# Third layer of a four-layer graph network: DMA transposes, splits further ahead, and long feature-major scans

## What was changed

- Transposes: TensorE's transposes and ScalarE's copies of them are gone. SyncE issues one `dma_start_transpose` for each group (128 x 1536 bf16, from SBUF to SBUF), which waits until the matmuls of the group two before are done. PSUM now has four places for `y`, and a group's matmuls wait for the same place's product of the group before.
- Splits: each pair of groups is split one pair further ahead; the gathers are 5 of 14 steps further ahead, 4 columns in a step.
- Products: `prod` has six places instead of four; in odd groups ScalarE takes two tiles instead of one, so VectorE has 5 products in two groups instead of 6. ScalarE's relu takes two tiles at once.
- Scans: the 32 scans of 56 elements that spread the destination rows become four of 448 (8 features laid end to end, with a mask whose first column is zero, and the carry put into the first element of each feature), and so do the 32 that sum by destination. ScalarE turns the rows to feature by feature and back (`turn_dst`, `place_dst`, `turn_rows`), and two DMAs a chunk load the eightfold mask from DRAM, where it is stored once. The source indices' tile serves as the space and is loaded again after the layer.

```diff
-TAKES = 5
+TAKES = 4
+AHEAD = 5
...
-        prod = prod_f[:, 0:4 * 768].rearrange("p (b w) -> p b w", b=4)
+        prod = prod_f[:, 0:6 * 768].rearrange("p (b w) -> p b w", b=6)
         h = prod_f[:, 0:NT * F].rearrange("p (t f) -> p t f", f=F)
         zero = prod_f[:, NT * F:NT * F + J]
...
-        turned01 = bank[0].bitcast(BF16).rearrange("p (j w) -> p j w", j=G)
-        turned2 = bank[1].bitcast(BF16)[:, 0:G * P].rearrange("p (j w) -> p j w", j=G)
-        y = psum[:, 2 * 512:8 * 512].rearrange("p (j a w) -> p j a w", j=3, a=2)
-        place = (0, 1, 0, 2)
+        y = psum[:, :].rearrange("p (j a w) -> p j a w", j=4, a=2)
+        def vector_products(cc, g):
+            return 5 * NG // 2 * cc + 5 * (g // 2) + 3 * (g % 2)
+        def product_place(g, j):
+            return j if j < 2 else j + 2 * (g % 2)
+        spare = src_idx[:, :].bitcast(F32)
+        by_feature = [t.rearrange("p (f j) -> p f j", j=JC) for t in (spare[:, 0:16 * JC], hid[:, :, :].rearrange(
+            "p b w -> p (b w)")[:, 128:128 + 16 * JC])]
+        eight = [spare[:, (16 + 4 * m) * JC:(20 + 4 * m) * JC].bitcast(BF16) for m in range(2)]
...
+            def load_eight(m, c):
+                first = c * JC + 1
+                at = slice(first, first + JC - 1) if isinstance(c, int) else bass.ds(first, JC - 1)
+                sp.dma_start(eight_rows[m][:, :, 1:JC], keep_rows[:, at].unsqueeze(1).broadcast_to([P, 8, JC - 1])
+                             ).then_inc(sem(f"eight_loaded{m}"), 16)
+            def load_dst_rows(c):
+                if not (isinstance(c, int) and c == 0):
+                    hold(sp, sem("dst_turned2"), 2 * c)
+                sp.dma_start(dst_rows[:, :].rearrange("p (j w) -> p j w", w=F), spread_rows(0, c)
                              ).then_inc(sem("dst_rows_loaded"), 16)
...
+            def turn(i, b, c, s):
+                n = c * NG + s
+                if s % 2 == 0:
+                    hold(sp, sem("split2"), c * NV + s // 2 + 1)
+                if not (isinstance(n, int) and n < 2):
+                    hold(sp, sem("column2"), G * (n - 1))
+                blocks = 3 * G * (s % 2)
+                sp.dma_start_transpose(
+                    tz_b[:, s % 2].rearrange("p j s e -> p (j s) e"),
+                    parts[:, (b + s // 2) % 2, blocks:blocks + 3 * G].rearrange("p j k f -> p (j k f)")
+                    ).then_inc(sem(f"transposed2_{s % 2}"), 16)
+                if s == 13:
+                    if not (isinstance(c, int) and c == 0):
+                        store_turned(1 - b, c - 1)
+                    load_eight(1, c)
+                if isinstance(c, int) and c >= NCH - 2:
+                    return
+                if s == 2:
+                    load_idx(2, b, c + 2)
+                if s == 12:
+                    load_a10(b, c + 2)
+                    load_dst_rows(c + 2)
+                    hold(sp, sem("dst_spread2"), c + 2)
+                    load_eight(0, c + 2)
...
             def step2(i, b, c, s):
-                if s < -(-JC // TAKES) and not (isinstance(c, int) and c >= NCH - 1):
-                    take_rows(i if b == 0 else i + 1, 1 - b, c + 1, TAKES * s, TAKES * (s + 1))
+                if s < NG - AHEAD:
+                    if not (isinstance(c, int) and c >= NCH - 1):
+                        take_rows(i if b == 0 else i + 1, 1 - b, c + 1, TAKES * (s + AHEAD), TAKES * (s + AHEAD + 1))
+                elif not (isinstance(c, int) and c >= NCH - 2):
+                    if s == NG - AHEAD:
+                        hold(pool, sem("split_rest"), NV * (c + 1))
+                    take_rows(i + 1, b, c + 2, TAKES * (s + AHEAD - NG), TAKES * (s + AHEAD - NG + 1))
                 if nxt := next_split(b, c, s):
-                    (split_rest if s % 2 == 0 else split_low)(*nxt)
+                    (split_low if s % 2 else split_rest)(*nxt)
...
             split_low(0, 0, 0)
+            split_rest(0, 0, 1)
+            split_low(0, 0, 1)
+            take_rows(0, 1, 1, 0, TAKES * AHEAD)
...
+                if isinstance(c, int) and c == NCH:
+                    return
+                n = c * NG + s
+                for pair in range(2):
+                    relu2(n, s, pair)
+                act.wait_ge(sem("relu2"), 2 * n + 2)
+                after(act, sem("summed2"), 2 * n - 2)
+                if s % 2:
+                    scale_tile(s, 2)
+                scale_tile(s, 3)
+                if nxt := next_split(b, c, s):
+                    (split_mid if s % 2 else split_high)(*nxt)
+                if not (isinstance(c, int) and c == NCH - 1):
+                    if s < 2:
+                        turn_dst(c + 1, s)
+                    if s in (5, 6):
+                        place_dst(1 - b, c + 1, s - 5)
+                if not (isinstance(c, int) and c == 0):
+                    if s == 3:
+                        tanh2(1 - b, c - 1)
+                    if s == 12:
+                        turn_rows(i, b, c - 1)
...
+                copy(by_feature[half], dst_rows[:, :].rearrange("p (j f) -> p f j", f=F)[:, 16 * half:16 * half + 16]
+                     ).then_inc(sem("dst_turned2"), 1)
...
+                    copy(z[:, :, 0:8], by_feature[0][:, 0:8].rearrange("p f j -> p j f"))
+                    ins = copy(z[:, :, ZV:ZV + 8], by_feature[0][:, 8:16].rearrange("p f j -> p j f"))
+                else:
+                    ins = copy(z[:, :, ZV + 8:ZA], by_feature[1].rearrange("p f j -> p j f"))
...
+                copy(orow(1, F), out_features.rearrange("p f j -> p j f")).then_inc(sem("rows_turned2"), 1)
+            def scale_tile(g, j):
+                to, of = [t.rearrange("p a (o k) -> p a o k", k=16) for t in
+                          (prod[:, product_place(g, j)].rearrange("p (a o) -> p a o", a=2), y[:, j, :, 0:NA])]
+                for k in range(16):
+                    ins = act.activation(to[:, :, :, k], of[:, :, :, k], ACT.Copy,
+                                         scale=hid[:, 0, 64 * (g % 2) + 16 * j + k:64 * (g % 2) + 16 * j + k + 1])
+                ins.then_inc(sem("act_wide2" if j == 2 else "act_product2"), 1)
+            def relu2(n, g, pair):
+                act.wait_ge(sem("column2"), G * n + 2 * pair + 2)
+                act.activation(hid[:, 0, 64 * (g % 2) + 32 * pair:64 * (g % 2) + 32 * (pair + 1)].rearrange("p (j k) -> p j k", k=16),
+                               y[:, 2 * pair:2 * pair + 2, 1, 3 * P:NB], ACT.Relu).then_inc(sem("relu2"), 1)
...
+                n, done = c * NG + s, vector_products(c, s)
+                pe.wait_ge(sem(f"transposed2_{s % 2}"), 16 * (NG // 2 * c + s // 2 + 1))
+                for j in range(G):
                     if j == 3:
-                        after(pe, sem("act_product2"), m)
+                        after(pe, sem("act_product2"), n)
+                    elif j == 2 and s % 2 == 0:
+                        after(pe, sem("act_wide2"), NG // 2 * c + s // 2)
                     else:
-                        after(pe, sem("product2"), 3 * m + (0, -1, 1)[j])
...
+                    rows_ = [tz_b[:, s % 2, j, q] for q in range(3)]
...
+                            pe.matmul(y[:, j, 1, 0:NB], rows_[1 + r],
+                                      wz[q][:, NA + r * NB:NA + (r + 1) * NB],
+                                      start=(r == 0 and q == 0), stop=(r == 1 and q == 1))
...
+            steps(pe, step2, 0)
...
+                    dve.wait_ge(sem("dst_turned2"), 2 * (c + 1))
+                    for half in range(2):
+                        t = by_feature[half][:, :, 0]
+                        ins = stt(t, carry_in[:, 16 * half:16 * half + 16], column(c), t, ALU.mult, ALU.max)
+                    ins.then_inc(sem("dst_begun2"), 1)
+                    dve.wait_ge(sem("dst_begun2"), c + 1)
+                    dve.wait_ge(sem("eight_loaded0"), 16 * (c + 1))
+                for q in range(2):
+                    t = by_feature[part][:, 8 * q:8 * q + 8].rearrange("p f j -> p (f j)")
+                    ins = scan(t, eight[0], t, 0.0, ALU.mult, ALU.max)
+                ins.then_inc(sem("dst_scanned2"), 1)
+                if part == 1:
+                    dve.wait_ge(sem("dst_scanned2"), 2 * (c + 1))
+                    for half in range(2):
+                        ins = dve.tensor_copy(carry_in[:, 16 * half:16 * half + 16], by_feature[half][:, :, JC - 1])
+                    ins.then_inc(sem("dst_spread2"), 1)
...
+                    t = out_features[:, :, 0]
+                    stt(t, carry[:, 0:F], column(c), t, ALU.mult, ALU.add).then_inc(sem("out_begun2"), 1)
+                    dve.wait_ge(sem("out_begun2"), c + 1)
+                    dve.wait_ge(sem("eight_loaded1"), 16 * (c + 1))
+                for q in range(2 * part, 2 * part + 2):
+                    t = out_flat[:, 8 * q * JC:8 * (q + 1) * JC]
+                    ins = scan(t, eight[1], t, 0.0, ALU.mult, ALU.add)
...
```

(149 more changed lines are left out.)

95 lines of the change are left out of this document (23 added, 72 removed).

## What the kernel has to compute

```python
def layer2(x, edge_src, edge_dst, edge_vec, emb, norm, W1, W2):
    xs = jnp.concatenate([x[edge_src, :8], x[edge_dst, :8]], axis=1)
    xv = jnp.concatenate([x[edge_src, 8:].reshape(E, 8, 3), x[edge_dst, 8:].reshape(E, 8, 3)], axis=1)
    y1, y2 = _sph(edge_vec)
    h = 2.0 ** 0.5 * jax.nn.relu(emb @ W1 / 10.0 ** 0.5)
    w = (h @ W2 / 16.0 ** 0.5).reshape(E, 7, 16, 8)
    wa_s, wb_s, wa_g, wb_g, wc, wd, we = [w[:, i] for i in range(7)]
    s_out = PW_S * (einsum('eu,euw->ew', xs, wa_s) + INV_SQRT3 * einsum('eui,ei,euw->ew', xv, y1, wb_s))
    g_out = PW_S * (einsum('eu,euw->ew', xs, wa_g) + INV_SQRT3 * einsum('eui,ei,euw->ew', xv, y1, wb_g))
    v_out = PW_V * (INV_SQRT3 * einsum('eu,ek,euw->ewk', xs, y1, wc) + INV_SQRT3 * einsum('eui,euw->ewi', xv, wd)
                    + einsum('eui,ea,iak,euw->ewk', xv, y2, W3J121, we))
    s_act, gates = 1.593 * jnp.tanh(s_out), 1.593 * jnp.tanh(g_out)
    edge_ftr = jnp.concatenate([s_act, (gates[:, :, None] * v_out).reshape(E, 24)], axis=1) * norm[:, None]
    return segment_sum(edge_ftr, edge_dst, num_segments=N)
...
x = x + layer2(jnp.maximum(_layernorm(x), 0.0), src, dst, edge_attr_3, edge_attr_10, edge_weight, W1, W2)
```

## Baseline

| | |
|---|---|
| time, median of 3 | 11587.6 us (11581.78 to 11594.36) |
| the profiled execution's own time | 11589.63 us |
| its span | 11587.8 us |
| mean granted TensorE clock | 0.829 of full speed |
| busy over the span | PE 67%, VectorE (DVE) 62%, ScalarE (ACT) 30%, GpSimd (POOL) 71% |
| `product` (L1486) | 1176 instructions, busy 1082.5 us, first start at 4523.5 us, last at 7825.6 us |
| DMA queue q1 (hardware) | 658730 packets, 269.24 MB, 10.7% of 16 engines' span |
| DMA queue q0 (software, the indirect gathers) | 250048 packets, 128.35 MB, 7.8% |

### Profiler output for the unedited kernel

The page is one execution under the profiler, slowest core; times in us unless marked ns, Lnnn a source line. Parts: engine busy times, 40 slices in busy tenths (PEclk is TensorE's granted clock), DMA queues, the critical chain, the costliest instruction groups (busy, mean ns, idle before and its releaser), DMA issues.

```text
span 11587.8 us, 134976 instructions
## 1 busy us (share of the span) xinstructions
PE 7813.8 (67%) x40912; PEld 4336.1 (37%) x40912; DVE 7190.8 (62%) x12427; ACT 3470.4 (30%) x11176; POOL 8259.0 (71%) x8210
## 2 busy tenths in 40 slices
PE   2289999528888812666666666663877775877772
PEld 2245555314444401333333333331444442444441
DVE  9622332236666643999999999994555552655553
ACT  0034433200000003777777777770000001000000
POOL 6777777577777767767767676746777775777776
PEclk9966666569999956999999999996988885988886
DMA  3135444211111111111111111101111111111111
GB/s 126 16 51 69 62 61 61 36 21 32 31 31 32 34 36 23 24 31 24 30 25 29 26 24 31 24 19 29 30 30 30 30 30 27 30 30 30 30 30 27
DMA packets 909217, 402.55 MB, mean 35 GB/s; under 512 B 752361, under 2 KB 879606, under 8 KB 908525
## 3 DMA queue, kind: packets, MB, share of 16 engines
q1 hardware_dynamic: 658730, 269.24, 10.7%
q0 software_dynamic: 250048, 128.35, 7.8%
HBM read 227.06 MB, written 169.99 MB: 34 GB/s over the span
## 4 chain that ended last, share of the span: by engine, by line
POOL 51%; issue 22%; DVE 15%; PE 5%; ACT 5%; DMA 1%; DVEq 1%; ACTq 0%; POOLq 0%; SPq 0%
POOL zin L482 32%; POOL ea L482 6%; ACT prod L744 4%; POOL fetched L482 4%; DVE prod L1486 3%; DVE att L1496 3%; DVE fetched L1496 3%; PE psum L944 3%; POOL spread L487 3%; POOL dst_rows L482 2%; POOL att L482 2%; POOL qtemp L482 2%; DVE zout L1158 2%; DVE zin L1183 1%; PE psum L949 1%
## 5 line engine op out<-in xcount | busy, mean ns | idle before, releaser
L482 POOL DMA_INDIRECT zin<-table,idx x5432 | 5311.0, 978 | 1695.8 <-issue 1580.6
L887 PE MATMUL psum<-zin,dst_rows 128*128 128x448 bf16 (+1 forms) x17640 | 3715.2, 368 | 1016.9 <-DVE dst_rows L1278 1013.7
L887 PEld LDWEIGHTS psum<-zin,dst_rows 128*128 128x128 bf16 x17640 | 1743.4, 100 | 2728.1 <-DVE dst_rows L1278 1073.1
L944 PE MATMUL psum<-wz,tz 128*128 128x400 bf16 x6272 | 1484.1, 364 | 1131.6 <-DVE prod L1486 1126.9
L638 ACT ACTIVATE dst_rows<-ident,rest 128x128 f32<-128x128 f32 x843 | 337.9, 401 | 4179.4 <-PE psum L878 4179.4
L744 ACT ACTIVATE prod<-psum,hid 128x48 f32<-128x48 f32 x6272 | 1262.2, 391 | 100.8 <-PE psum L949 81.2
L944 PEld LDWEIGHTS psum<-wz,tz 128*128 128x128 bf16 x6272 | 597.6, 104 | 1750.0 <-DVE prod L1486 1262.6
L1486 DVE TENSOR_TENSOR prod<-psum,hid 128x768 f32<-128x768 f32 x1176 | 1082.5, 948 | 224.1 <-ACT hid L754 188.5
L1289 DVE TENSOR_TENSOR hid<-psum,dst_rows 128x448 f32<-128x448 f32 (+1 forms) x840 | 526.3, 627 | 982.7 <-PE psum L887 982.7
L605 ACT ACTIVATE tz<-psum 128x512 bf16<-128x512 bf16 (+4 forms) x1205 | 857.3, 759 | 755.7 <-PE psum L853 411.8
L1278 DVE TENSOR_TENSOR dst_rows<-psum,part_row 128x896 bf16<-128x896 f32 x843 | 909.2, 1078 | 16.7 <-DVE carry L1324 10.0
(11 more groups left out here) (268 smaller groups left out, 7762.3 us busy)
## 6 DMA issues: line engine op xcount, KB each, us to landing
rows<-zout SPq DMA_DIRECT2D x112, 896.0 KB, 3.9
zin<-table,idx POOLq DMA_INDIRECT x5432
rows<-zout SPq DMA_DIRECT2D x28, 952.0 KB, 3.9
spread<-ea SPq DMA_DIRECT2D x33, 784.0 KB
zin<-in_a SPq DMA_DIRECT2D x28, 896.0 KB, 10.7
zin<-spread SPq DMA_DIRECT2D x28, 896.0 KB, 16.8
dst_rows<-spread SPq DMA_DIRECT2D x28, 896.0 KB
ea<-table,src_idx POOLq DMA_INDIRECT x728
```

The costliest lines, as they stand in the source:

```text
L482: return pool.indirect_dma_start(out=dst, out_offset=None, in_=src, in_offset=bass.IndirectOffsetOnAxis(ap=index, axis=0))
L887: ins = pe.matmul(picked_p[odd][:, 0:n], hot_rows[odd][:, way, :], thirds(k)[third][:, way, :], start=(way == 0 and third == 0), stop=(way ...
L944: ins = pe.matmul(y[:, place[j], 1, 0:NB], rows_[1 + r], wz[q][:, NA + r * NB:NA + (r + 1) * NB], start=(r == 0 and q == 0), stop=(r == 1 ...
```

## A guess before measuring

VectorE was taken to bound the third layer; 119 us a chunk falling to 107 or 108 over 28 chunks gives 320 us less, 20 us back at the layer's ends: 11290 us, range 11100 to 11490.

## Measured

The kernel now needs 2.0% more time.

The changed kernel takes 11805.68 us (median of 4 runs, 11797.43 to 11821.37), against 11584.69 us before: a ratio of 1.0196, 95% interval 1.0184 to 1.0208. It is 221 us slower, where 11290 us was forecast. The third layer's `product` runs from 4488.9 to 8035.6 us, 3547 us instead of 3303. A chunk takes 127 us instead of 119, and 28 times 8 us is the whole loss.

What follows compares the result with a forecast made beforehand.

Steps and rivals of the forecast that it cites:

- The waits: Third layer, VectorE: 9 us a chunk left for waits, somewhat more than the 7.6 of before.
- The sum: Third layer: 119 to 107 or 108 us a chunk, 28 chunks, 320 us less, 20 us back at both ends.
- the strongest way to lose: DMA transposes queued behind stores and mask loads: at 9.5 us a group the layer grows 430 us, to 12020; slower 0.15.
- ScalarE's turning copies: Third layer, ScalarE: turning rows adds some 6 us a chunk; ScalarE reaches about 90 us, still below VectorE.
- The uneven load on ScalarE: Two tiles in odd groups, one in even, with little slack in PSUM; covered by the 9 us a chunk of waits.
- VectorE's work: Third layer: VectorE needs about 98 us a chunk instead of 112.
- The 6 us of products: 7 of 42 products in a chunk leave VectorE at 0.92 us each, 6.4 us.
- the scans: VectorE's small scans take 16 us a chunk; eight scans of 448 should take 8 us, between 5 and 16.
- The estimate of 1.8 us of transfer: DMA transposes move 393 KB a group, 1.8 us at queue q1's rate, against 8.4 us for a group.
- TensorE's transposes and ScalarE's copies: TensorE's transposes leave an engine that did not bound; on ScalarE 1.54 us of copies a group go, 1.6 us of scaling comes.

## Looking back

### Why the prediction was wrong

The forecast was 11290 us, 300 us faster; the kernel takes 11806 us, 221 us slower. The main cause of the loss is what the long scans brought with them, on SyncE and ScalarE. With the 32 short scans put back twice a chunk, and the DMA transposes, the splits and gathers further ahead and ScalarE's second tile in odd groups kept, the kernel took 11579 us, which is 227 us less and the time of before. Of these, 134 us are one wait in SyncE's queue: the store of a chunk's rows, ahead of the next transposes, waits for ScalarE.

**The waits were the step that failed.** The sum allowed VectorE 9 us of waits in a chunk; it has 22. Three things fill them, each shown by a run.

1. SyncE's order, 134 us. The prediction named the queueing of transposes behind stores and mask loads as the strongest way to lose, but priced it as transfer time for every group. What costs is a wait: the store of a chunk stands ahead of the next transpose and waits for ScalarE's turning of the rows, so that TensorE stood idle for 10 us at the chunk's end (store issued at 6520.4 us, transposes at 6522.1, matmuls at 6528.2). With the store issued two groups later, with the same bytes, the kernel took 11672 instead of 11806 us.
2. ScalarE's turning copies. They were put at 6 us a chunk and take 11.5, since they step through SBUF by 32 or 56 elements: 3.64 us for 1792 elements, and 1.81 us in a run that read the same number in order. Cut to one column of 56 in most chunks, they left the kernel with the later store 50 us faster still. This agrees with the Trainium skill, page "SBUF — State Buffer", section "Door 1: The DMA port swizzle", by which accesses that go from one 16-byte line to another pay a penalty.
3. The uneven load on ScalarE. The prediction saw that ScalarE takes two tiles in odd groups and one in even, and left too little for it. ScalarE is full for only 75% of the time, but it works in order, so the relus that VectorE needs stand behind 6.3 us of scaling and the copies: in the kernel with the later store, ScalarE was at other work for 73 of the 95 us that VectorE's products waited for relus in a millisecond. With the tile given back to VectorE, 6 us more work a chunk on the busier engine, the kernel with the later store was 72 us faster (11600 us). With the short scans the same edit gave only 24 us (11579 to 11554.5), so the second tile hurts mostly next to the turning copies, and the prices of the three are not to be added up. The tile was meant as a gain, and in both pairs of runs it is a loss.

**VectorE's work was mis-sized too.** It was to fall from 112 to 98 us a chunk; it fell to 104.6. The 6 us of products came as forecast (38.6 to 32.5), and the scans nearly: eight of 448 elements take 9.3 us a chunk instead of 16, where 8 was forecast (1 us of it is of the second kind below). Two terms were left out.

- The new layout, some 1.7 us a chunk. Combining a chunk's results now writes feature by feature, with a stride of 56 elements, and the median of such an instruction is 1.03 us instead of 0.73, three times a chunk; the carries put into the first elements are three more instructions, 0.8 us by their medians. The diff shows both.
- Overlap with GpSimd, some 3 us a chunk. From 5400 to 7400 us of the kernel before, 17 of VectorE's instructions beside products and sums took over 0.3 us more than the median of their group, 0.8 us a chunk in all; in the changed kernel it was 56 instructions and 3.9 us a chunk. In the traces every one of them overlaps a subtraction of GpSimd's.

All of VectorE's work beside products and sums went from 29.2 to 27.7 us a chunk, so the change saved 1.5 us there, and the turning copies cost ScalarE eight times that.

**The transposes were right.** The estimate of 1.8 us of transfer for each was near: with the transposes, the fourth PSUM place and the splits and gathers further ahead alone, the hardware DMA queue's share rose from 9.1% to 36.5% of 16 engines in a millisecond with 119 of them, which is 2.3 us each. That kernel took 11554.5 us, a ratio of 0.9975 to before (0.9964 to 0.9986), and TensorE waited for transposes for 9 us in a millisecond.

**Why that part gains only 31 us.** TensorE's transposes and ScalarE's copies did not bound, as said. VectorE's idle time did shrink, from 64 to 29 us in a millisecond, but its work grew by 3 us a chunk for the same instructions. Its scans meet GpSimd's subtractions more often: eight scans of 56 elements take 1.91 us by themselves and 4.03 us when a subtraction of 1.64 us falls among them, while products from PSUM (0.95 us) and sums (1.74 us) stayed as they were. By the Trainium skill, page "SBUF — State Buffer", section "Who interferes with whom", a VectorE instruction with two SBUF inputs contends with a GpSimd instruction that reads SBUF, and the loser waits for the whole instruction; the trace agrees in kind, with 2.1 us more for an overlap of 1.64 us. By the same count as above, the instructions that took over 0.3 us too long make 3.9 us a chunk in this kernel (54 of them, all overlapping a subtraction) against 0.8 before, which is the 3 us. No run moved the subtractions, so that the overlap makes them long rests on the traces alone.

What stays open: of the 93 us that the long scans still cost once the store was out of the way, 43 us are neither SyncE's order nor the length of ScalarE's copies. One candidate is VectorE's wait for the turned rows of the destinations, 29 us in a millisecond. It stayed at 25 us with the copies cut short, and went below 1 us with the second tile taken off ScalarE, so it seems to lie in the work ahead of the copies. Another is the work bunched in one group of a chunk (15 us for that group, 11 with the short scans). No run isolates either.

### What to carry to other kernels

Before an instruction is moved to an in-order queue that feeds the critical engine, look at every wait ahead of it there: here the transfer of the store ahead of transposes did little harm (TensorE waited for them for 11 us in a millisecond), and the wait for another engine's last step of a chunk cost 134 us. An engine at 75% can still set the pace if short results that others need stand behind its long blocks. A layout change is priced by all the instructions that write and read the new layout, not by those it was made for. An instruction that moves in time can also meet another engine's work, and its duration of before then no longer holds.

### What the runs showed of the hardware

- VectorE's scan took 1.07 us for 448 elements and 1.91 us for eight of 56, which makes 2.1 ns an element and 0.12 us for each instruction: eight short scans in one saved 0.84 us of 1.91, no more.
- A DMA transpose of 128 x 1536 bf16 within SBUF takes SyncE 1.43 us to issue (the median of 392) and, without the store's wait for ScalarE ahead of it, kept up with groups of 8 us next to the gathers; the DMA engines' share of busy time rose from 0.14 to 0.39 or 0.40.
- VectorE's scans and other instructions with two inputs in SBUF took 0.3 to 2.1 us more than the median of their group in some cases (17 in 2000 us before, 56 after), and every one of these overlapped a subtraction of GpSimd's; not every overlap made one long.
- Without TensorE's transposes the granted clock of the stretch was 0.80 to 0.83 instead of 0.92 in every run. In the fastest of these kernels (11554.5 us) its 400-column matmuls took 402 ns in the mean instead of 365. VectorE was idle there for only 29 us of 1000, so the slower matmuls can have cost little in that kernel; no run tests this alone.
